# The slot softmax of a mixture-of-experts kernel computed in two halves of five tiles instead of once over ten

## The chip, the core and the metric

The kernel runs on one core of a Trainium2 chip. The metric is the device time of one execution in microseconds (us). The engines are TensorE (PE; its weight loads are listed apart as PEld), VectorE (DVE), ScalarE (ACT), GpSimd (POOL) and SyncE (SP). Each engine works through its own list of instructions in the order in which they are written, and the lists meet through semaphores.

## What is computed

The input x has 8 sequences of 512 tokens of width 128, so 4096 tokens or 32 tiles of 128. Three blocks follow each other, each on a layer-normalised input:

```
x = x + 0.5 * ffn(layernorm(x))       # first mixture of experts
x = x + ssm(layernorm(x))             # state-space layer over the sequence
x = x + 0.5 * ffn(layernorm(x))       # second mixture of experts

ffn(tokens):                          # 8 experts, F = 512, capacity 160
    probs = softmax(tokens @ gate_w)
    expert = argmax(probs)
    pos = rank of the token among those of its expert (kept if < 160)
    h = relu(expert_input @ w1[e])
    out[token] = probs[token, e] * (h @ w2[e])
```

Only 8 * 160 = 1280 slots exist, so most tokens leave a mixture-of-experts block unchanged. The whole softmax is needed for the tokens that hold a slot, since the chosen probability multiplies the output.

## The kernel before

**Two passes over the slots.** Each mixture of experts is a routing part (which token holds which slot) and a pass `slots(n)`, n = 0 and 1. The 1280 slots are 10 tiles of 128, and also 8 experts of 160. POOL fetches the token rows of the ten tiles with ten indirect transfers (L293) into `xg`, and at the end writes ten tiles of new rows `xnew` back with ten indirect transfers, the scatters (L302). In the first pass the scatters go to a scratch copy of x in memory (`x_scratch` in the profile), which one transfer of SP (L254) fills first, after the last fetch has landed; the first scatter waits for that fill (L299). In the second pass the rows are in `out` already and nothing has to be filled.

**The steps of a pass.** Three lists of step names (L228 to L234), one each for PE, DVE and ACT, set the order on each engine, and are the same for both passes. With i for the tile or the expert:

- `i` (tile): DVE takes mean and variance of the fetched rows and centres them (L605 to L607); PE turns the tile (L850); ACT copies it out of the bank (L386).
- `l`: PE multiplies the turned tile by the gate weights (L855). On DVE `l` is `half_prob`: it scales the logits by the inverse deviation and subtracts their maximum (L612 to L619). On ACT `g` takes the deviations (a Sqrt, L403) and then runs a dummy Exp, which makes ACT load the table of that function (L404), and `e` takes the exponentials (L407). On DVE `f` is `half_prob_end`: sum, reciprocal and the weight of each slot (L622 to L625). Before the change `l`, `g`, `e` and `f` each stand once on DVE and ACT, for all ten tiles together.
- `u` (expert): PE multiplies by w1 in two halves of two chunks (L868), ACT applies Relu to each half (L394).
- `d` (expert): PE multiplies by w2 (L879), DVE copies the result out (L634).
- `o` (tile): PE turns 128 columns of the results back to rows (L888), DVE multiplies by the weight and adds the fetched rows (`xnew`, L642).
- `x` on PE is filler matmuls (L758); `p` on DVE is a part of a table for the state-space layer, in the first pass only.

**Waits that matter here.** `u` needs its slots turned and copied, and the Relus of the expert before. `d` needs both Relus of its own expert. `o` needs the copies of all experts whose columns it turns (`experts_before`), and the row `o` two before to be done. On DVE `l` waits for the logits of PE; on ACT `e` waits for DVE's `l`; on DVE `f` waits for ACT's `e`. Logits and the turned rows share bank 2 (rows use 2 and 3 in turn), so the first row waits for `lg_r`.

**Between the passes.** When the ten scatters of the first pass have landed, SP loads the eight sequences `x1` (L258), PE runs filler matmuls (L940 and L942), and the state-space layer begins with the statistics of sequence 0 on DVE.

Of the kernel before, what the change touches and what calls it, by code (L numbers as in the profile page):

```python
# [5 lines left out]
def macaron_moe_ssm_kernel(nc, x_in, x_turned, a_params, b_w, c_w_turned, d_skip, gate_w, w1, w2,  # L6
# [37 lines left out]
    with ctx:  # L44
# [178 lines left out]
        def steps(text):  # L223
# [4 lines left out]
        pe_steps = steps("i0 x1 i1 x2 u0 i2 d0 i3 u1 i4 l0 l1 u2 i5 d1 i6 i7 l2 l3 l4 l5 u3 i8 i9 d2 l6 l7 l8 l9 "  # L228
                         "u4 o0 o1 d3 u5 o2 o3 d4 o4 u6 o5 d5 u7 o6 d6 o7 d7 o8 o9")

        dve_steps = steps("i0 i1 i2 i3 i4 d0 i5 i6 i7 i8 d1 i9 d2 l0 f0 o0 o1 d3 p7 "
                          "o2 o3 d4 p8 o4 o5 d5 o6 d6 o7 d7 o8 o9")

        act_steps = steps("i0 i1 u0 i2 i3 u1 i4 u2 i5 i6 i7 u3 i8 i9 g0 e0 u4 u5 u6 u7")  # L234
# [120 lines left out]
        def _(act):  # L355
# [27 lines left out]
            def slots(n):  # L383
# [14 lines left out]
                for kind, i in act_steps:  # L398
                    if kind == "i":
                        slot_in(i)  # L400
                    elif kind == "g":
                        act.wait_ge(centered, n * NS + NS)
                        nc.scalar.activation(gsd[:, :], gmv[:, :, 1], ACT.Sqrt, bias=eps[:, 0:1]).then_inc(gsd_r, 1)  # L403
                        nc.scalar.activation(table_load[:, 1:2], eps[:, 0:1], ACT.Exp)  # L404
                    elif kind == "e":
                        act.wait_ge(lg_r, n + 1)
                        nc.scalar.activation(pe_[:, :, :], lg[:, :, :], ACT.Exp).then_inc(pe_r, 1)  # L407
                    else:
                        relu(i)
# [43 lines left out]
        def _(dve):  # L453
# [148 lines left out]
            def slots(n):  # L602
# [7 lines left out]
                def half_prob():  # L610

                    dve.wait_ge(gsd_r, n + 1)  # L612
                    link(V.reciprocal(grs[:, :], gsd[:, :]))
                    dve.wait_ge(slot_logits, n + 1)
                    link(V.tensor_tensor(lg[:, :, :], bank[2][:, 0:NS * E].rearrange("p (t e) -> p t e", e=E),
                                         grs[:, :].unsqueeze(2).broadcast_to([P, NS, E]), ALU.mult))
                    link(V.reduce_max(lgx[:, :], lg[:, :, :], axis=AX))
                    V.tensor_tensor(lg[:, :, :], lg[:, :, :], lgx[:, :].unsqueeze(2).broadcast_to([P, NS, E]),
                                    ALU.subtract).then_inc(lg_r, 1)  # L619

                def half_prob_end():
                    dve.wait_ge(pe_r, n + 1)  # L622
                    link(V.reduce_sum(psm[:, :], pe_[:, :, :], axis=AX))
                    link(V.reciprocal(prc[:, :], psm[:, :]))
# [440 lines left out]
```

## Time and profile before

| | |
|---|---|
| median of 3 runs | 193.41 us (192.21 to 193.88) |
| the profiled execution: its own time | 192.6 us |
| its span, first to last instruction | 190.8 us |
| PE busy | 155.8 us (82%), of which filler matmuls 39.0 us |
| DVE busy | 111.6 us (58%) |
| POOL busy | 87.4 us (46%) |
| ACT busy | 56.7 us (30%) |
| mean granted TensorE clock | 0.907 of full speed |

The busy shares are means over stages with different limits. By the timeline the first pass over the slots runs from about 31 us (first fetch) to 69 us (last scatter), the state-space layer with the second routing from 70 to 152 us, and the second pass from 152 us to the end of the span. Of PE's two levels (1.2 and 2.4 GHz) the granted clock of 1.00 is the upper one and 0.50 the lower.

### The profile page before, as it was taken

To read this page: it belongs to the slowest core of one execution; us is meant where nothing else is said; L and a number is where in the kernel's file an instruction comes from. 1 tells how busy PE (TensorE), PEld (TensorE's weight loads), DVE (VectorE), ACT (ScalarE), POOL (GpSimd) and SP (SyncE) were. 2 spreads that over 40 slices of the span, in tenths; PEclk is the share of its full clock that TensorE was granted. 3 is DMA by queue.
4 is the path that set the end of the run, shared out by engine and by line. 5 is a ranking of instruction groups with operands and counts; after the bars stand their busy time and mean duration, and the time that the engine had idled before them with its cause. 6 is when DMAs were issued, how large, how long until landed. Compare 5 with 4: busy or idle time off the path is not lost. (4 is left out here: it accounts for less than half of the span.)

```text
span 190.8 us, 2723 instructions
## 1 busy us (share of the span) xinstructions
PE 155.8 (82%) x884; PEld 111.3 (58%) x884; DVE 111.6 (58%) x361; ACT 56.7 (30%) x136; POOL 87.4 (46%) x90
## 2 busy tenths in 40 slices
PE   6999699989996917976797787898699858999930
PEld 3134474589995402436486466387598416999920
DVE  1043957765774005484866979999965536635330
ACT  3311200145633003570744661621200002464300
POOL 2400004772027730559579779578120077503772
PEclk9999996999999985996999999799657996999995
DMA  5999900126601119500110110110100211200110
GB/s 145 350 355 325 304 9 15 41 55 220 247 3 57 57 46 293 132 0 2 55 55 3 55 55 0 55 39 20 56 1 0 58 40 43 55 0 17 43 55 28
DMA packets 17309, 16.16 MB, mean 85 GB/s; under 512 B 1520, under 2 KB 14448, under 8 KB 17264
## 3 DMA queue, kind: packets, MB, share of 16 engines
q1 hardware_dynamic: 15648, 13.11, 22.7%
q0 software_dynamic: 1280, 2.62, 4.8%
q10 hardware_dynamic: 368, 0.26, 0.5%
q8 instruction: 7, 0.11, 0.2%
q14 instruction: 6, 0.05, 0.1%
HBM read 12.59 MB, written 5.51 MB: 95 GB/s over the span
## 5 line engine op out<-in xcount | busy, mean ns | idle before, releaser
L758 PE MATMUL bank<-warm_in,ones_bf 128*128 128x512 bf16 x139 | 39.0, 425 | 7.4 <-DMA x<-x_scratch 5.2
L758 PEld LDWEIGHTS bank<-warm_in,ones_bf 128*128 128x128 bf16 x139 | 14.0, 109 | 28.2 <-issue 11.0
L293 POOL DMA_INDIRECT xg<-x,tok x10 | 10.2, 1019 | 25.7 <-DVE tok L598 22.9
L868 PE MATMUL bank<-xcT,w1s 128*128 128x160 f32 x128 | 21.6, 314 | 0.0
L340 POOL TENSOR_TENSOR zs<-z,st 128x512 f32<-128x512 f32 x8 | 14.2, 1769 | 16.2 <-DVE z L730 16.2
L879 PE MATMUL bank<-hT,w2s 128*128 128x160 f32 x128 | 20.6, 305 | 0.8 <-ACT hT L394 0.8
L868 PEld LDWEIGHTS bank<-xcT,w1s 128*128 128x128 f32 x128 | 18.7, 197 | 0.9 <-issue 0.5
L879 PEld LDWEIGHTS bank<-hT,w2s 128*128 128x128 f32 x128 | 18.3, 194 | 1.5 <-ACT hT L394 0.8
L935 PE MATMUL bank<-g,zc 128*128 128x128 f32 x56 | 12.7, 311 | 7.5 <-issue 4.6
L394 ACT ACTIVATE hT<-bank 128x320 f32<-128x320 f32 x32 | 13.7, 436 | 16.3 <-PE bank L868 14.9
L293 POOL DMA_INDIRECT xg<-out,tok x10 | 10.1, 1006 | 16.1 <-DVE tok L598 13.4
L935 PEld LDWEIGHTS bank<-g,zc 128*128 128x128 f32 x56 | 9.8, 219 | 12.9 <-issue 12.9
L302 POOL DMA_INDIRECT x_scratch<-xnew,tok x10 | 9.9, 988 | 14.7 <-DVE xnew L642 12.0
L386 ACT COPY xcT<-bank 128x128 f32<-128x128 f32 x20 | 4.9, 266 | 37.6 <-PE bank L850 37.6
L302 POOL DMA_INDIRECT out<-xnew,tok x10 | 9.9, 988 | 11.8 <-DVE xnew L642 9.9
L425 ACT ACTIVATE u<-x,snb,srs 128x128 f32<-128x128 f32 x32 | 13.2, 482 | 3.6 <-DVE snb L675 3.6
L317 POOL TENSOR_TENSOR ud<-u,dsk 128x512 f32<-128x512 f32 x8 | 10.1, 1266 | 8.1 <-ACT u L425 8.1
L660 DVE BATCH_NORM_STATS2 sstat<-x 128x6 f32<-128x128 f32 x32 | 6.9, 278 | 11.3 <-DMA x<-x_scratch 11.3
L936 PE MATMUL bank<-g,zs 128*128 128x128 f32 x56 | 11.8, 296 | 0.0
L634 DVE COPY eoT<-bank 128x160 f32<-128x160 f32 x16 | 5.2, 325 | 10.8 <-PE bank L879 10.8
L333 POOL TENSOR_TENSOR vb<-vq,st 128x512 f32<-128x512 f32 x8 | 10.1, 1268 | 2.6 <-ACT vq L434 2.6
L730 DVE TENSOR_TENSOR_SCAN z<-va,vb 128x512 f32<-128x512 f32 x8 | 10.7, 1339 | 0.1
(152 smaller groups left out, 281.8 us busy)
## 6 DMA issues: line engine op xcount, KB each, us to landing
xt<-x_turned SPq DMA_DIRECT2D x8, 256.0 KB, 5.7
w1s<-w SPq DMA_DIRECT2D x2, 1024.0 KB, 8.4
w2s<-w SPq DMA_DIRECT2D x8, 256.0 KB, 7.3
x<-x_scratch SPq DMA_DIRECT2D x8, 256.0 KB, 4.9
out<-x SPq DMA_DIRECT2D x8, 256.0 KB, 2.3
cl<-const_late SPq DMA_DIRECT2D x1, 256.0 KB, 5.4
ce<-const_early ACTq DMA_DIRECT2D x1, 254.0 KB, 4.6
xg<-x,tok POOLq DMA_INDIRECT x10, 2.6
```

Source lines behind the costliest of these rows:

```text
L293: pool.indirect_dma_start(xg[:, j, :], None, (x_rows, out_rows)[n], bass.IndirectOffsetOnAxis(ap=tok[:, j:j + 1], axis=0), bounds_check=T ...
L302: pool.indirect_dma_start((x1_dram, out_rows)[n], bass.IndirectOffsetOnAxis(ap=tok[:, j:j + 1], axis=0), xnew[:, j, :], None, bounds_check ...
L317: nc.gpsimd.tensor_tensor(ud[:, :, :], u[:, b % 2, :, :], dsk[:, :].unsqueeze(1).broadcast_to([P, TB, D]), ALU.mult).then_inc(ud_r, 1)
L340: nc.gpsimd.tensor_tensor(zs[:, b % 2, :], z[:, :], st[:, 0:SEQ], ALU.mult).then_inc(zs_r, 1)
L394: nc.scalar.activation(hT[:, e % 2, half * HC:(half + 1) * HC, :], bank[4 + half][:, 0:HC * CAP] .rearrange("p (c s) -> p c s", c=HC), ACT ...
L425: ins = nc.scalar.activation(u[:, b % 2, c, :], x1[:, b * TB + c, :], ACT.Identity, bias=snb[:, b % 2, c:c + 1], scale=srs[:, b % 2, c:c + 1])
L730: V.tensor_tensor_scan(z[:, :], va[:, :], vb[:, :], 0.0, ALU.add, ALU.add).then_inc(z_r, 1)
L758: M(bank[to][:, :], ones_bf[:, :], warm_in[:, :], start=True, stop=True)
L868: ins = M(bank[4 + half][:, c * CAP:(c + 1) * CAP], w1s[:, i, ch * P:(ch + 1) * P], xcT[:, i * CAP:(i + 1) * CAP], start=True, stop=True)
L879: ins = M(bank[6 + i % 2][:, 0:CAP], w2s[:, i, c, :], hT[:, i % 2, c, :], start=(c == 0), stop=(c == FC - 1))
L935: M(bank[6][:, cs], zc[:, b % 2, cs], g1[:, 0:D], start=True, stop=False)
L936: ins = M(bank[6][:, cs], zs[:, b % 2, cs], g2[:, 0:D], start=False, stop=True)
```

## The change

The ten tiles are split into two halves, tiles 0 to 4 and 5 to 9 (`SOFT`). Each of `l`, `g`, `e` and `f` stands twice on its engine, over five tiles; the logits of the second half go to bank 3 instead of bank 2. The three lists of steps are rewritten so that the weights of the first half are ready before the experts are half done, and rows `o` and their scatters start between the matmuls of experts 3 to 7. No arithmetic of the results changes.

```diff
--- before.py
+++ after.py
@@ -225,13 +225,15 @@
 
 
 
-        pe_steps = steps("i0 x1 i1 x2 u0 i2 d0 i3 u1 i4 l0 l1 u2 i5 d1 i6 i7 l2 l3 l4 l5 u3 i8 i9 d2 l6 l7 l8 l9 "
-                         "u4 o0 o1 d3 u5 o2 o3 d4 o4 u6 o5 d5 u7 o6 d6 o7 d7 o8 o9")
-
-        dve_steps = steps("i0 i1 i2 i3 i4 d0 i5 i6 i7 i8 d1 i9 d2 l0 f0 o0 o1 d3 p7 "
-                          "o2 o3 d4 p8 o4 o5 d5 o6 d6 o7 d7 o8 o9")
-
-        act_steps = steps("i0 i1 u0 i2 i3 u1 i4 u2 i5 i6 i7 u3 i8 i9 g0 e0 u4 u5 u6 u7")
+        pe_steps = steps("i0 x1 i1 x2 u0 i2 d0 i3 u1 l0 l1 i4 d1 l2 l3 l4 u2 i5 i6 d2 u3 o0 i7 o1 d3 i8 o2 u4 i9 o3 "
+                         "d4 l5 l6 l7 l8 l9 u5 o4 d5 u6 o5 d6 u7 o6 d7 o7 o8 o9")
+
+        dve_steps = steps("i0 i1 i2 i3 i4 d0 l0 i5 f0 d1 i6 d2 i7 o0 o1 i8 d3 o2 i9 o3 d4 l1 f1 o4 p7 d5 o5 "
+                          "p8 d6 o6 d7 o7 o8 o9")
+
+        act_steps = steps("i0 i1 u0 i2 i3 u1 i4 g0 u2 e0 i5 i6 u3 i7 i8 i9 u4 g1 e1 u5 u6 u7")
+
+        SOFT = [(0, 5), (5, NS)]
 
         block = ctx.enter_context(nc.Block())
 
@@ -399,12 +401,15 @@
                     if kind == "i":
                         slot_in(i)
                     elif kind == "g":
-                        act.wait_ge(centered, n * NS + NS)
-                        nc.scalar.activation(gsd[:, :], gmv[:, :, 1], ACT.Sqrt, bias=eps[:, 0:1]).then_inc(gsd_r, 1)
+                        j0, j1 = SOFT[i]
+                        act.wait_ge(centered, n * NS + j1)
+                        nc.scalar.activation(gsd[:, j0:j1], gmv[:, j0:j1, 1], ACT.Sqrt, bias=eps[:, 0:1])\
+                            .then_inc(gsd_r, 1)
                         nc.scalar.activation(table_load[:, 1:2], eps[:, 0:1], ACT.Exp)
                     elif kind == "e":
-                        act.wait_ge(lg_r, n + 1)
-                        nc.scalar.activation(pe_[:, :, :], lg[:, :, :], ACT.Exp).then_inc(pe_r, 1)
+                        j0, j1 = SOFT[i]
+                        act.wait_ge(lg_r, 2 * n + i + 1)
+                        nc.scalar.activation(pe_[:, j0:j1, :], lg[:, j0:j1, :], ACT.Exp).then_inc(pe_r, 1)
                     else:
                         relu(i)
 
@@ -607,33 +612,37 @@
                     ins = V.tensor_scalar(xc[:, j, :], xg[:, j, :], gmv[:, j, 0:1], None, ALU.subtract)
                     ins.then_inc(centered, 1)
 
-                def half_prob():
-
-                    dve.wait_ge(gsd_r, n + 1)
-                    link(V.reciprocal(grs[:, :], gsd[:, :]))
-                    dve.wait_ge(slot_logits, n + 1)
-                    link(V.tensor_tensor(lg[:, :, :], bank[2][:, 0:NS * E].rearrange("p (t e) -> p t e", e=E),
-                                         grs[:, :].unsqueeze(2).broadcast_to([P, NS, E]), ALU.mult))
-                    link(V.reduce_max(lgx[:, :], lg[:, :, :], axis=AX))
-                    V.tensor_tensor(lg[:, :, :], lg[:, :, :], lgx[:, :].unsqueeze(2).broadcast_to([P, NS, E]),
+                def half_prob(h):
+
+                    j0, j1 = SOFT[h]
+                    js, wd = slice(j0, j1), j1 - j0
+                    dve.wait_ge(gsd_r, 2 * n + h + 1)
+                    link(V.reciprocal(grs[:, js], gsd[:, js]))
+                    dve.wait_ge(slot_logits, 2 * n + h + 1)
+                    link(V.tensor_tensor(lg[:, js, :],
+                                         bank[2 + h][:, 0:wd * E].rearrange("p (t e) -> p t e", e=E),
+                                         grs[:, js].unsqueeze(2).broadcast_to([P, wd, E]), ALU.mult))
+                    link(V.reduce_max(lgx[:, js], lg[:, js, :], axis=AX))
+                    V.tensor_tensor(lg[:, js, :], lg[:, js, :], lgx[:, js].unsqueeze(2).broadcast_to([P, wd, E]),
                                     ALU.subtract).then_inc(lg_r, 1)
 
-                def half_prob_end():
-                    dve.wait_ge(pe_r, n + 1)
-                    link(V.reduce_sum(psm[:, :], pe_[:, :, :], axis=AX))
-                    link(V.reciprocal(prc[:, :], psm[:, :]))
-                    link(V.scalar_tensor_tensor(gscale[:, :], grs[:, :], 0.5, prc[:, :], ALU.mult, ALU.mult))
+                def half_prob_end(h):
+                    js = slice(*SOFT[h])
+                    dve.wait_ge(pe_r, 2 * n + h + 1)
+                    link(V.reduce_sum(psm[:, js], pe_[:, js, :], axis=AX))
+                    link(V.reciprocal(prc[:, js], psm[:, js]))
+                    link(V.scalar_tensor_tensor(gscale[:, js], grs[:, js], 0.5, prc[:, js], ALU.mult, ALU.mult))
 
                 for kind, i in dve_steps:
                     if kind == "i":
                         slot_in(i)
                     elif kind == "l":
-                        half_prob()
+                        half_prob(i)
                     elif kind == "d":
                         dve.wait_ge(eo_ps, n * E + i + 1)
                         V.tensor_copy(eoT[:, i * CAP:(i + 1) * CAP], bank[6 + i % 2][:, 0:CAP]).then_inc(eo_sb, 1)
                     elif kind == "f":
-                        half_prob_end()
+                        half_prob_end(i)
                     elif kind == "p":
                         if n == 0:
                             powers(i, i + 1)
@@ -852,9 +861,12 @@
                     elif kind == "l":
                         pe.wait_ge(slotT_sb, n * NS + i + 1)
                         pe.wait_ge(indexed, n + 1)
-                        ins = M(bank[2][:, i * E:(i + 1) * E], xcT[:, i * P:(i + 1) * P], gate[:, :],
-                                start=True, stop=True)
-                        if i == NS - 1:
+                        h = int(i >= SOFT[1][0])
+                        if i == SOFT[1][0]:
+                            pe.wait_ge(row_sb, n * NS + 4)
+                        ins = M(bank[2 + h][:, (i - SOFT[h][0]) * E:(i - SOFT[h][0] + 1) * E],
+                                xcT[:, i * P:(i + 1) * P], gate[:, :], start=True, stop=True)
+                        if i + 1 in (SOFT[0][1], SOFT[1][1]):
                             ins.then_inc(slot_logits, 1)
                     elif kind == "u":
                         if n == 0 and i % (E // 2) == 0:
@@ -882,7 +894,9 @@
                     else:
                         pe.wait_ge(eo_sb, n * E + min(E, experts_before(i)))
                         if i == 0:
-                            pe.wait_ge(lg_r, n + 1)
+                            pe.wait_ge(lg_r, 2 * n + 1)
+                        if i == SOFT[1][0]:
+                            pe.wait_ge(lg_r, 2 * n + 2)
                         if i >= 2:
                             pe.wait_ge(row_sb, n * NS + i - 1)
                         nc.tensor.transpose(bank[2 + i % 2][:, 0:P], eoT[:, i * P:(i + 1) * P], ident)\
```

Three places in the built programs show the move. Line numbers in the rows of the change are some lines higher than before. A row with x4 is four instructions alike.

The first place is DVE, in a pass over the slots, from the copy of expert 0 (`eoT`) on. BN_STATS, BN_AGGR and TENSOR_SCALAR are one tile's step `i`. Before:

```order
L634 COPY eoT<-bank 128x160
L605 BN_STATS gstat<-xg 128x6
L606 BN_AGGR gmv<-gstat 128x2
L607 TENSOR_SCALAR xc<-xg,gmv 128x128
L605 BN_STATS gstat<-xg 128x6
L606 BN_AGGR gmv<-gstat 128x2
L607 TENSOR_SCALAR xc<-xg,gmv 128x128
L605 BN_STATS gstat<-xg 128x6
L606 BN_AGGR gmv<-gstat 128x2
L607 TENSOR_SCALAR xc<-xg,gmv 128x128
```

With the change:

```order
L643 COPY eoT<-bank 128x160
L620 RECIPROCAL grs<-gsd 128x5
L622 TENSOR_TENSOR lg<-bank,grs 128x40
L625 TENSOR_REDUCE lgx<-lg 128x5
L626 TENSOR_TENSOR lg<-lg,lgx 128x40
L610 BN_STATS gstat<-xg 128x6
L611 BN_AGGR gmv<-gstat 128x2
L612 TENSOR_SCALAR xc<-xg,gmv 128x128
L632 TENSOR_REDUCE prob_sum<-prob_e 128x5
L633 RECIPROCAL prob_rc<-prob_sum 128x5
L634 SCALAR_TENSOR_TENSOR gscale<-grs,prob_rc 128x5
L643 COPY eoT<-bank 128x160
```

Before, tiles 5, 6 and 7 follow at once; now the four instructions of `l0` stand ahead of tile 5, and `f0` and the copy of expert 1 stand between tiles 5 and 6.

The second place is ACT in a pass, around tile 9 (the last `xcT` copy) and the functions that need a table. `hT` x2 is one expert's Relus. Before, from the Relus of expert 3:

```order
L394 ACTIVATE hT<-bank 128x320 x2
L386 COPY xcT<-bank 128x128 x2
L403 ACTIVATE gsd<-gmv,eps 128x10
L404 ACT_TABLE_LOAD
L404 ACTIVATE table_load<-eps 128x1
L407 ACTIVATE prob_e<-lg 128x80
L394 ACTIVATE hT<-bank 128x320 x8
```

With the change, from the Relus of expert 3:

```order
L396 ACTIVATE hT<-bank 128x320 x2
L388 COPY xcT<-bank 128x128 x3
L396 ACTIVATE hT<-bank 128x320 x2
L406 ACT_TABLE_LOAD
L406 ACTIVATE gsd<-gmv,eps 128x5
L408 ACT_TABLE_LOAD
L408 ACTIVATE table_load<-eps 128x1
L412 ACTIVATE prob_e<-lg 128x40
L396 ACTIVATE hT<-bank 128x320 x6
```

Before, two tiles' copies follow the Relus of expert 3, and one table load (Exp) stands ahead of expert 4. Now three copies (tiles 7, 8 and 9) stand ahead of the Relus of expert 4, and two table loads (Sqrt and again Exp) between experts 4 and 5; another Exp load stands earlier in the pass.

The third place is PE at the end of a pass, from the w1 matmuls (`w1s`) of expert 6 on; `w2s` marks the w2 matmuls. Before:

```order
L868 MATMUL bank<-xcT,w1s 128x160 x4
L888 MATMUL bank<-ce,eoT 128x128
L879 MATMUL bank<-hT,w2s 128x160 x4
L868 MATMUL bank<-xcT,w1s 128x160 x4
L888 MATMUL bank<-ce,eoT 128x128
L879 MATMUL bank<-hT,w2s 128x160 x4
L888 MATMUL bank<-ce,eoT 128x128
L879 MATMUL bank<-hT,w2s 128x160 x4
L888 MATMUL bank<-ce,eoT 128x128 x2
```

With the change:

```order
L880 MATMUL bank<-xcT,w1s 128x160 x4
L902 MATMUL bank<-ce,eoT 128x128
L891 MATMUL bank<-hT,w2s 128x160 x4
L880 MATMUL bank<-xcT,w1s 128x160 x4
L902 MATMUL bank<-ce,eoT 128x128
L891 MATMUL bank<-hT,w2s 128x160 x4
L902 MATMUL bank<-ce,eoT 128x128 x3
```

Before, the w1 matmuls of the next expert stand between an expert's w1 and its w2 matmuls. Now only one turned row stands there (the same holds for expert 5), and the row between the last two w2 groups is gone.

## Rows read from the trace of the kernel before

**Rows 1.** Chain of waits, second pass; columns: start us, us, what.

```profile
163.22 1.09 PE bank L868 x8
...
167.15 0.22 PE bank L850 x2
167.37 0.79 PE bank L855 x8
```

**Rows 2.** Timeline of POOL, second pass: start us, us, engine line op names xcount [idle before].

```profile
174.60 1.02 POOL L302 DMA_INDIRECT out<-xnew,tok  x1 [9.02 <-DVE xnew L642]
...
186.24 0.98 POOL L302 DMA_INDIRECT out<-xnew,tok  x1 [0.30 <-issue]
```

**Rows 3.** Timeline of POOL, first pass, first and last of ten scatters.

```profile
56.04 1.02 POOL L302 DMA_INDIRECT x_scratch<-xnew,tok  x1 [12.00 <-DVE xnew L642]
...
67.67 0.98 POOL L302 DMA_INDIRECT x_scratch<-xnew,tok  x1 [0.30 <-issue]
```

**Rows 4.** DMA issues on the page: names, queue, count, us to landing.

```profile
x_scratch<-x SPq DMA_DIRECT2D x1, 9.6
```

**Rows 5.** View of the tile x_scratch: duration ns, first and last start us.

```profile
L254 SPq DMA_DIRECT2D x_scratch<-x x1: 556/556/556, 45.6 to 45.6; - x1
```

**Rows 6.** Timeline of DVE, second pass.

```profile
163.39 0.28 DVE L605 BATCH_NORM_STATS2 gstat<-xg 128x6 f32<-128x128 f32 x1
...
163.93 0.38 DVE L607 TENSOR_SCALAR xc<-xg,gmv 128x128 f32<-128x128 f32 x1
...
171.56 0.24 DVE L615 TENSOR_TENSOR lg<-bank,grs 128x80 f32<-128x80 f32 x1 [0.41 <-PE bank L855]
...
172.69 0.23 DVE L623 TENSOR_REDUCE prob_sum<-prob_e 128x10 f32<-128x80 f32 x1 [0.34 <-ACT prob_e L407]
...
173.41 0.61 DVE L642 SCALAR_TENSOR_TENSOR xnew<-bank,gscale,xg 128x128 f32<-128x128 f32 x2
...
183.70 0.61 DVE L642 SCALAR_TENSOR_TENSOR xnew<-bank,gscale,xg 128x128 f32<-128x128 f32 x2 [0.42 <-PE bank L888]
```

**Rows 7.** Timeline of PE, second pass.

```profile
163.06 1.25 PE L868 MATMUL bank<-xcT,w1s 128*128 128x160 f32 x8
...
170.50 0.95 PE L855 MATMUL bank<-gate,xcT 128*128 128x8 f32 x8
...
181.66 1.26 PE L879 MATMUL bank<-hT,w2s 128*128 128x160 f32 x8
```

**Rows 8.** Timeline of ACT, second pass.

```profile
163.80 0.98 ACT L394 ACTIVATE hT<-bank 128x320 f32<-128x320 f32 x2 [0.28 <-PE bank L868]
...
170.03 0.33 ACT L403 ACTIVATE gsd<-gmv,eps 128x10 f32<-128x10 f32 x1
170.37 1.28 ACT L404 ACT_TABLE_LOAD   x1
171.67 0.20 ACT L404 ACTIVATE table_load<-eps 128x1 f32<-128x1 f32 x1
...
172.56 0.75 ACT L394 ACTIVATE hT<-bank 128x320 f32<-128x320 f32 x2
```

**Rows 9.** Timeline of PE between the passes.

```profile
61.62 6.00 PE L758 MATMUL bank<-warm_in,ones_bf 128*128 128x512 bf16 x27 [0.60 <-DVE xnew L642]
72.86 5.38 PE L758 MATMUL bank<-warm_in,ones_bf 128*128 128x512 bf16 x15 [5.25 <-DMA x<-x_scratch]
78.08 0.60 PE L925 MATMUL bank<-ce,u 128*128 128x128 f32 x4
```

**Rows 10.** Timeline of ACT between the passes, first normalised sequence.

```profile
74.97 1.65 ACT L425 ACTIVATE u<-x,snb,srs 128x128 f32<-128x128 f32 x4 [0.51 <-DVE snb L675]
```

**Rows 11.** Timeline of DVE, first pass, last two rows.

```profile
60.95 0.61 DVE L642 SCALAR_TENSOR_TENSOR xnew<-bank,gscale,xg 128x128 f32<-128x128 f32 x2 [0.42 <-PE bank L888]
```

**Rows 12.** Stretches of 1 us, PE: window, length, PE busy, PEclk, DMA, GB/s.

```profile
155.00:156.00 1.00, 0.00 (x0) 1.00 0.20 41
...
159.00:160.00 1.00, 1.00 (x5) 0.50 0.24 66
```

## The prediction

> **What bounds the kernel now.** I read the page's chain of waits first, then the timeline of each engine over the two passes on the slots. In the second pass the chain lies on PE without a gap from expert 1 on: an expert's w1 or w2 group takes 1.09 us, two turned tiles 0.22, four logit products 0.79 [rows 1]. At the end it crosses to DVE and POOL. The ten scatters start at 174.60 and the last at 186.24 [rows 2], which is 1.29 us for each; POOL is never out of work between them. The last two rows are done at 183.70 + 0.61 = 184.31 [rows 6]. A first scatter starts 0.85 us after its row is there: the first row is ready at 173.41 + 0.34 = 173.75, the scatter starts at 174.60 [rows 2, 6]. So scatter 8 could start at 184.04 + 0.85 = 184.89, and starts at 184.95: PE and POOL arrive together, and neither has slack. In the first pass it is different. The scatters run from 56.04 to 67.67 [rows 3], but the rows end at 60.95 + 0.61 = 61.56 [rows 11]. The first scatter starts 0.85 us after the fill has landed (45.6 + 9.6 = 55.2) [rows 4, 5]: there the fill sets the start, and up to 6 us of lateness of PE are partly hidden. The first pass is the second pass 122.75 us earlier (183.70 against 60.95 [rows 6, 11]), so one walk serves for both.
>
> **The change, step by step, at second-pass times.** It adds per pass seven small DVE instructions and two table loads, removes nothing, and moves steps. The arithmetic itself costs little; what counts is who now waits in line.
>
> *Tile 5 behind the logits.* Until expert 1's w1 group (starts 163.06 [rows 7]) nothing moves. Its Relus end at 163.80 + 0.98 = 164.78 [rows 8], so w2 of expert 1 runs 164.84 to 165.93, and the three logit products now put there 0.60 more, to 166.53. DVE can read logits 0.27 after the last is issued (170.50 + 0.79 + 0.27 = 171.56 [rows 1, 6, 7]), here at 166.80, and spends 0.79 on scaling, maximum and subtraction (to 172.35, the 0.34 before the sum at 172.69 being the exponentials [rows 6]; taken whole, though the columns are half). DVE takes its list in order, so tile 5, done at 163.39 to 164.2 before [rows 6], starts at 167.60 and is centred 0.92 later at the most (163.39 to 163.93 + 0.38), about 168.5. PE is through w1 of expert 2 at 167.65 and waits for tile 5: **0.8 us**.
>
> *Tile 6 behind the exponentials.* The exponentials stand on ACT behind the Relus of expert 2, which end at 168.25 (w1 start + 1.72, as 163.06 to 164.78 [rows 7, 8]); they are there at 168.45. DVE's sum, reciprocal and weight take 0.72 (172.69 to 173.41 [rows 6]), then comes the copy of expert 1, which was ready long ago, then tile 6, centred at about 170.3. PE has nothing between tiles 5 and 6 but the two turns: **1.7 us** more.
>
> *Experts 3 and 4.* Then w2 of expert 2 170.4 to 171.5, w1 of expert 3 to 172.6. Three short waits (tiles 7 and 8, w2 of expert 3 for its Relus) sum to 0.45; the first row is done at 173.30, the second at 173.6, so the first scatter moves from 174.60 to 174.15. Tile 9 is turned at 176.1, after w1 of expert 4 (174.7 to 175.8), but on ACT its copy stands ahead of the Relus of expert 4. These run from 176.5 to 177.25 (0.75 for two that wait together [rows 8]), and w2 of expert 4 starts at 177.3: **1.3 us** with tile 9's own wait.
>
> *The second half's table loads.* Then the Sqrt load, Sqrt, Exp load and dummy: 1.28 + 0.33 + 1.28 + 0.2 = 3.1, to 180.3. The logits of tiles 5 to 9 are issued at 178.4 to 179.4, read at 179.65, ready for ACT at 180.45; so the loads are just hidden by the logit chain here. Exponentials and the Relus of expert 5 behind them end at 181.4, where w1 of expert 5 ended at 180.5 and one turned row is all that covers: **0.9 us**. Here the trace and a rule differ. A load takes 1.28 us and the dummy starts 0.02 after it; Sqrt ends at 170.36 and the load starts at 170.37 [rows 8]. The Trainium skill ("ScalarE: Activation LUTs", *What ACT_TABLE_LOAD costs*) adds a drain of about 1.38 us to the 1.28, some 2.66 us per switch, and its section *Table sets: the hidden batching unit* asks to do all exponentials together, then all square roots; by an estimate from that page the three loads of a pass would cost some 3 us more than the sum here. The row has no such drain and is taken.
>
> *Tail.* Experts 5, 6 and 7 now have their w2 right behind their own w1: start to start 1.72 + 0.05 against 1.09 + 0.11, so **0.56 us** for each of experts 6 and 7 (expert 5's is in the 0.9). One wait of 0.42 before the last w2 group goes. Walked on: w2 of expert 7 starts at 187.15; from its start to the last row it is 184.31 - 181.66 = 2.65 [rows 6, 7], so the last row is at 189.8, against 184.31: **+5.5 us** on PE. On POOL: row 6 at 187.14 and its scatter at 187.99; row 7 at 189.03, scatter at 189.88, then 191.17 and 192.46, against 186.24 [rows 2]: **+6.2 us**. What follows the last scatter keeps its length.
>
> *First pass.* The same walk: rows 0 to 4 are back before 59.1, so scatters 0 to 4 keep their places behind the fill. Row 6 is at 64.39, its scatter at 65.24; row 7 at 66.28, scatters 7 to 9 at 67.13, 68.42 and 69.71, against 67.67 [rows 3]: **+2.0 us**. The two p steps on DVE lie between rows and fall in its idle time.
>
> *PE's clock.* After an idle stretch the granted clock was 0.50 where it had been 1.00 [rows 12]. With the level down, the 15 fillers between the passes took 5.38 us, where 27 at the upper level took 6.00, so 15 would take 3.33 [rows 9]: a fall costs from 0 to 2.05. In each pass the waits for tiles 5 and 6 leave PE idle for 2.5 us out of 2.7, while the idle stretch around 155.5 was followed by a fall by 159 [rows 12]. I take one fall in the two passes, at 2.05 less the 0.35 of short waits that it swallows: **+1.7**, ends 0 and +4.1. Between the passes the reverse: the 27 fillers start with the last row, at 61.6 + 5.5 = 67.1, end at 73.1, and the first sequence lands at 72.86 + 2.0, so PE is idle 1.8 us instead of 5.25 [rows 9]. If the level holds, the turning of sequence 0 is no longer held by fillers and starts when it is normalised (74.97 + 1.65 = 76.62, plus 2.0) instead of at 78.08 + 2.0 [rows 9, 10]: **-1.4**, ends 0 and -1.4. I take -1.4, since 1.8 us is a third of the idle time after which the fillers were slow.
>
> Sum: 2.0 + 6.2 + 1.7 - 1.4 = +8.5. On the profiled execution (192.6, span 190.8) that is 201.1; the median shown is 0.8 above that execution, so **201.9 us**.
>
> **The rivals.**
> - *The waits are smaller.* DVE and ACT reach the shared steps earlier than my walk, or the first pass is hidden whole by the fill, or no level falls: half of the sum to three quarters, 196 to 199 us. For: the first pass has 6 us between its last row and last scatter. Against: each wait is a matter of order on one engine, not of speed.
> - *The levels fall in both passes and the relief does not come*: 2.0 + 6.2 + 3.4 = 11.6, 205 us. For: idle of this length was followed by a fall before.
> - *A table switch is longer than the load shows.* The exponentials and expert 5's Relus come 1.38 us later for each of two loads ahead of them, less than 0.25 of cover: 2.5 us, and the first load adds 0.65 ahead of tile 6; with both passes +6.3: 208 us. Against: the rows of the load have no gap on either side.
> - *It works as a pipeline and is faster.* If the first half's weights are ready when DVE comes to them, tile 5 and 6 don't wait, and POOL's line of ten scatters decides: it starts 0.45 earlier, and the 0.42 before the last w2 group is gone; with the relief between the passes that is 0.45 + 1.4 = 1.9, 191.5 us. It decides only where `l0` on DVE is reached after 166.8; by the rows it is reached near 163.5. Without the relief the time is 193, no change.
>
> **How the numbers follow.** A measurement of this kernel can tell about 1% (1.9 us) from no change. Chances: my forecast (199 to 204 us) 0.62, smaller waits 0.14, both falls 0.11, longer switches 0.03, no change 0.06, faster 0.04. The range 196.5 to 205.5 holds the first three nearly whole, about 0.85, and its ends are the sum without falls and with a third of the waits gone, and with both falls and no relief. Slower by over 1%: 0.90; within 1%: 0.06; faster: 0.04.
>
> **What would show it.** In the profile of the changed kernel PE idles for VectorE's centring (tiles 5 and 6) some 2.5 us in each pass; DVE waits for the logits and for the exponentials; ACT has two table loads more per pass, 1.28 us each; the w2 groups of experts 4 to 7 wait for Relus; scatters of the second pass have gaps after the fourth. It would be wrong if PE ran through expert 2 to 7 without gaps, if the scatters of the second pass stayed in one line, or if the last row came within 2 us of its place before.

## The result, and the profile after

The changed kernel takes 200.59 us (median of 10 runs, 198.18 to 203.09) against 192.36 us of the kernel before on the same chips (10 runs). The medians differ by 8.2 us, and the ratio is 1.0415 with a 95% interval of 1.037 to 1.046, which is 8.0 us on 192.36; the sum in the prediction said 8.5. Medians here and below are over all runs of a kernel, while ratios leave out its slower executions, so the two can differ a little. The profiled execution of the changed kernel took 198.54 us with a span of 196.7 and was among its quickest; against the profiled execution before (192.6, 190.8) it is 5.9 us longer. Where a part of the difference between 5.9 and 8.2 lies is told below.

The scatters of the second pass, from the timeline of POOL (start us, us, engine, line, operation, names, count, idle before), answer to [rows 2]:

```profile
173.45 1.01 POOL L304 DMA_INDIRECT out<-xnew,tok  x1 [8.61 <-DVE xnew L651]
...
177.35 0.98 POOL L304 DMA_INDIRECT out<-xnew,tok  x1 [0.30 <-issue]
182.02 0.98 POOL L304 DMA_INDIRECT out<-xnew,tok  x1 [3.69 <-DVE xnew L651]
184.62 0.98 POOL L304 DMA_INDIRECT out<-xnew,tok  x1 [1.62 <-DVE xnew L651]
187.59 0.98 POOL L304 DMA_INDIRECT out<-xnew,tok  x1 [1.99 <-DVE xnew L651]
189.59 0.98 POOL L304 DMA_INDIRECT out<-xnew,tok  x1 [1.02 <-DVE xnew L651]
...
192.16 0.98 POOL L304 DMA_INDIRECT out<-xnew,tok  x1 [0.30 <-issue]
```

The first scatter is indeed earlier, 173.45 against 174.60. Four go in line, then POOL waits for rows 4, 5, 6 and 7, and the last starts at 192.16 against 186.24. The first four scatters got ahead and then had nothing to do.

Where the rows were late is in the timeline of PE in the same pass (L859 turns a tile, L880 is w1, L891 is w2). The whole pass lies 0.75 us earlier than before (w1 of expert 1 at 162.31 against 163.06 in [rows 7]):

```profile
162.31 1.25 PE L880 MATMUL bank<-xcT,w1s 128*128 128x160 f32 x8
...
165.86 1.33 PE L880 MATMUL bank<-xcT,w1s 128*128 128x160 f32 x8
167.58 0.33 PE L859 MATMUL bank<-ce,xc 128*128 128x128 f32 x1 [0.38 <-DVE xc L612]
169.60 0.33 PE L859 MATMUL bank<-ce,xc 128*128 128x128 f32 x1 [1.70 <-DVE xc L612]
169.77 1.26 PE L891 MATMUL bank<-hT,w2s 128*128 128x160 f32 x8
...
172.64 1.35 PE L891 MATMUL bank<-hT,w2s 128*128 128x160 f32 x8
...
176.78 1.35 PE L891 MATMUL bank<-hT,w2s 128*128 128x160 f32 x8 [0.92 <-ACT hT L396]
...
180.89 1.35 PE L891 MATMUL bank<-hT,w2s 128*128 128x160 f32 x8 [0.45 <-ACT hT L396]
...
183.86 1.35 PE L891 MATMUL bank<-hT,w2s 128*128 128x160 f32 x8 [0.42 <-ACT hT L396]
...
186.82 1.35 PE L891 MATMUL bank<-hT,w2s 128*128 128x160 f32 x8 [0.42 <-ACT hT L396]
```

The two turns of tiles 5 and 6 end an idle time each, named after VectorE's centring; from expert 4 on each w2 group waits for ScalarE's Relus. The idle time given in a bracket is shorter than the gap between starts, since the matmuls' ends are modelled. Why tiles 5 and 6 are late stands in the timeline of DVE:

```profile
164.60 0.19 DVE L620 RECIPROCAL grs<-gsd 128x5 f32<-128x5 f32 x1 [1.88 <-ACT gsd L406]
166.12 0.20 DVE L622 TENSOR_TENSOR lg<-bank,grs 128x40 f32<-128x40 f32 x1 [1.32 <-PE bank L867]
...
166.70 0.28 DVE L610 BATCH_NORM_STATS2 gstat<-xg 128x6 f32<-128x128 f32 x1
...
167.83 0.20 DVE L632 TENSOR_REDUCE prob_sum<-prob_e 128x5 f32<-128x40 f32 x1 [0.30 <-ACT prob_e L412]
...
168.72 0.28 DVE L610 BATCH_NORM_STATS2 gstat<-xg 128x6 f32<-128x128 f32 x1
```

DVE stands 1.88 us for the deviations and 1.32 for the logits before tile 5 may start (at 166.70; before the change it started at 163.39, [rows 6]), and tile 6 starts behind sum, reciprocal, weight and a copy, at 168.72. VectorE is idle and blocked at once.

Three stretches add up to the 5.9 us of the two traces, taken from the first fetch, the last scatter and the first statistics on `x1` in each:

| stretch | before | changed | difference |
|---|---|---|---|
| start to first fetch | 31.10 | 30.75 | -0.35 |
| first pass, first fetch to last scatter | 36.57 | 39.05 | +2.48 |
| last scatter to first sequence in place | 5.17 | 5.29 | +0.12 |
| state-space layer and routing, to the second first fetch | 79.94 | 76.93 | -3.01 |
| second pass, first fetch to last scatter | 33.46 | 40.14 | +6.68 |

### The profile page after: what moved, and what is told of

It is laid out like the page before. It is cut to its first block and busy times, and to the rows that moved or that the text cites. A ratio compares the mean times of both kernels' runs of the same rounds, so it can differ in the third digit from the quotient of the medians.

```text
span 196.7 us, 2751 instructions
## 1 busy us (share of the span) xinstructions
PE 157.5 (80%) x884; PEld 109.9 (56%) x884; DVE 113.5 (58%) x375; ACT 63.5 (32%) x146; POOL 87.6 (45%) x90
## 5 line engine op out<-in xcount | busy, mean ns | idle before, releaser
L767 PE MATMUL bank<-warm_in,ones_bf 128*128 128x512 bf16 x139 | 36.5, 404 | 3.8 <-DMA x<-x_scratch 1.8
L767 PEld LDWEIGHTS bank<-warm_in,ones_bf 128*128 128x128 bf16 x139 | 13.5, 105 | 22.9 <-issue 8.1
L891 PE MATMUL bank<-hT,w2s 128*128 128x160 f32 x128 | 21.9, 314 | 5.3 <-ACT hT L396 4.3
L891 PEld LDWEIGHTS bank<-hT,w2s 128*128 128x128 f32 x128 | 18.3, 194 | 8.9 <-ACT hT L396 7.0
L880 PE MATMUL bank<-xcT,w1s 128*128 128x160 f32 x128 | 21.4, 312 | 0.0
L880 PEld LDWEIGHTS bank<-xcT,w1s 128*128 128x128 f32 x128 | 18.7, 196 | 0.9 <-issue 0.5
L949 PE MATMUL bank<-g,zc 128*128 128x128 f32 x56 | 11.5, 288 | 7.0 <-issue 4.2
L949 PEld LDWEIGHTS bank<-g,zc 128*128 128x128 f32 x56 | 8.8, 197 | 12.1 <-issue 12.1
L859 PE MATMUL bank<-ce,xc 128*128 128x128 f32 x20 | 6.3, 317 | 7.1 <-DVE xc L612 6.9
L739 DVE TENSOR_TENSOR_SCAN z<-va,vb 128x512 f32<-128x512 f32 x8 | 11.4, 1420 | 0.1
L950 PE MATMUL bank<-g,zs 128*128 128x128 f32 x56 | 11.2, 282 | 0.0
```

What stands on the lines that cost most here:

```text
L739: V.tensor_tensor_scan(z[:, :], va[:, :], vb[:, :], 0.0, ALU.add, ALU.add).then_inc(z_r, 1)
L767: M(bank[to][:, :], ones_bf[:, :], warm_in[:, :], start=True, stop=True)
L880: ins = M(bank[4 + half][:, c * CAP:(c + 1) * CAP], w1s[:, i, ch * P:(ch + 1) * P], xcT[:, i * CAP:(i + 1) * CAP], start=True, stop=True)
L891: ins = M(bank[6 + i % 2][:, 0:CAP], w2s[:, i, c, :], hT[:, i % 2, c, :], start=(c == 0), stop=(c == FC - 1))
L949: M(bank[6][:, cs], zc[:, b % 2, cs], g1[:, 0:D], start=True, stop=False)
L950: ins = M(bank[6][:, cs], zs[:, b % 2, cs], g2[:, 0:D], start=False, stop=True)
```

## Experiments

Each kernel ran beside the kernel before on the same chip, with 6 to 12 runs, the one with more table loads with 4 and the repeat of the changed kernel with one. Theory A: the order of the new lists makes the engines wait for each other (VectorE at tiles 5 and 6, ScalarE at expert 4, TensorE in the tail, the matmuls of experts 5 to 7), and in the first pass the fill hides a part. Theory B: the splitting itself and the additional table loads cost the time.

**VectorE's order alone.**

```diff
-dve: i0 i1 i2 i3 i4 d0 l0 i5 f0 d1 i6 d2 i7 o0 ...
+dve: i0 i1 i2 i3 i4 d0 i5 i6 l0 d1 i7 f0 d2 o0 ...
```

> The changed kernel with one edit on VectorE: tiles 5 and 6 are centred ahead of the first half's logits, and its sums come behind tile 7. If the place of those steps in VectorE's list is the cause of the 2.5 us of idle TensorE before the w2 matmuls of expert 2, that group starts 2.1 us earlier in each pass, the second pass ends 2.1 us earlier, the first about 2 us earlier (its last scatter near 67.7), and the time is about 4 us under the changed kernel: 196.5 (ratio 1.021 to the kernel before). Rival: the extra table loads and the two small softmax chains are the cost, so the idle time only moves to the next wait for ScalarE, and the time stays within 1 us of 200.6.

Measured: 196.34 us, ratio 1.020 (1.010 to 1.031). From first fetch to last scatter the second pass takes 190.55 - 152.37 = 38.18 us against 40.14, the first 37.13 against 39.05: 2.0 and 1.9 us less. The interval lies below that of the changed kernel (1.037 to 1.046). Half of the loss is the place of two steps, `l0` and `f0`, in VectorE's list.

**TensorE's tail alone.**

```diff
-pe: ... u5 o4 d5 u6 o5 d6 u7 o6 d7 o7 o8 o9
+pe: ... u5 o4 u6 d5 o5 u7 d6 o6 d7 o7 o8 o9
```

> The changed kernel with one edit on TensorE: in the tail the w1 group of the next expert stands again between an expert's w1 and w2 groups (experts 5 to 7). If the w2 groups wait for their own expert's Relus, 0.6 us three times, the last w2 group starts 1.7 us earlier in each pass and the time falls by about 3.4 us to 197.2 (ratio 1.025). Rival: POOL's line of scatters sets the end, and an earlier last row gains nothing: 200.6.

Measured: 197.56 us, ratio 1.036 (1.027 to 1.045). From w2 of expert 4 to w2 of expert 7 it is 185.83 - 177.31 = 8.52 us, where it was 186.82 - 176.78 = 10.04: 1.5 less in each pass instead of 1.7. The passes are shorter by as much, 37.60 and 38.64 us against 39.05 and 40.14. The median fell by 3.0, but the ratio by only 0.005 (1.0 us), and its interval overlaps that of the changed kernel: the gain of 1.5 in a pass is seen in the trace, its worth in the whole time is not measured well.

**ScalarE's order alone.**

```diff
-act: ... i7 i8 i9 u4 g1 e1 u5 u6 u7
+act: ... i7 i8 u4 i9 g1 e1 u5 u6 u7
```

> The changed kernel with one edit on ScalarE: the Relus of expert 4 stand ahead of the copy of tile 9 instead of behind it. The w2 group of expert 4 starts 0.9 us earlier in each pass; the two table loads start earlier as well, so that the 0.9 is kept: about 1.8 us less, 198.8 (ratio 1.033). Rival: the table loads behind it take up the gain (their chain ended within 0.1 us of the logits before), and only 0 to 0.3 us is left: 200.4.

Measured: 199.48 us, ratio 1.042 (1.033 to 1.051): by the median 1.1 under the changed kernel, by the ratio the same, and by the interval not to be told from it. The trace shows the step itself: w2 of expert 4 starts 177.48 - 175.70 = 1.78 us after its w1 instead of 176.78 - 174.08 = 2.70, and from w2 of expert 3 to w2 of expert 7 it is 13.29 instead of 14.18, so the 0.9 is kept. The passes are 0.7 and 0.6 us shorter (38.34 against 39.05, 39.58 against 40.14). In the second one TensorE's clock fell behind tiles 5 and 6 and not at the start of the pass, which takes back 0.3 (below).

**The three edits together.**

> The changed kernel with the three edits together: VectorE's tiles 5 and 6 ahead of the first logits, ScalarE's Relus of expert 4 ahead of tile 9's copy, TensorE's tail as before. If the order is the whole cause and the three prices add (4.3, 1.1 and 3.0 us by the runs so far), the time is 192.3 (ratio 0.998); first pass bound by the fill again. Rival: another wait of the new lists (ScalarE's loads before expert 5) shows up once the others are gone: 194 to 196.

Measured: 192.76 us, ratio 0.994 (0.988 to 0.999). With the order undone in three places the loss is gone from the total, though the halves and all table loads are still there. But the passes are not as before: the second takes 185.03 - 149.28 = 35.75 us against 33.46, so the rival has a part; the shorter middle part (77.70 against 79.94) and first pass (35.33 against 36.57, where the fill landed earlier) pay for it. What is left stands around expert 5. The w2 group of expert 4 starts 21.85 us after the first fetch (before the change 22.36), that of expert 5 26.95 (before 24.75). Between them TensorE now has ten logit products and the w1 groups of experts 5 and 6; for Relus behind the second half's loads it stands idle 0.27 us only, so most of this is work that stands later in the list, and not the loads.

**The split with the lists of before.** Both halves stand where the one stood, and one Exp load serves both:

```diff
-dve: ... i9 d2 l0 f0 o0 o1 ...          act: ... i8 i9 g0 e0 u4 ...
+dve: ... i9 d2 l0 l1 f0 f1 o0 o1 ...    act: ... i8 i9 g0 g1 e0 e1 u4 ...
```

> The softmax in two halves, but with the lists of steps of the kernel before (both halves back to back where the one stood, one Exp load for both). It prices the split apart from the new order. The rows of the second pass start 0.7 to 1.3 us later, since the second chain of small VectorE instructions stands ahead of them, and POOL's line of scatters there has no slack; in the first pass the fill hides it: +1.0 us, 193.7 (ratio 1.005). If the split were the cause of the loss, the time would be near 200.

Measured: 193.48 us, ratio 1.001 (0.997 to 1.006). The first scatter of the second pass starts 22.24 us after the first fetch against 21.82, and the pass takes 33.88 against 33.46. The split costs 0.4 us in that pass and nothing that the total shows, so theory B falls for the split. The additional table loads are not in this kernel; the three edits together keep them all and lose nothing in the total.

**Two more table loads.** Behind the second half's Exp a dummy Sqrt and a dummy Exp were added on ScalarE.

```diff
+ if i == 1:
+     nc.scalar.activation(table_load[:, 2:3], eps[:, 0:1], ACT.Sqrt)
+     nc.scalar.activation(table_load[:, 3:4], eps[:, 0:1], ACT.Exp)
```

> The changed kernel with one more Sqrt and Exp (two more table loads) on ScalarE behind the second half's own, in each pass. The loads ended within 0.1 us of the logits they wait for, so nearly all of it lies on the path: 2 * (1.28 + 0.2 + 0.02) = 3.0 us per pass if the load costs what its row shows, 6.0 in all, 206.5 (ratio 1.072). By the Trainium skill (ScalarE: Activation LUTs, What ACT_TABLE_LOAD costs) there would be some 1.4 us more for each switch, 5.5 us more in all, 212.

Measured: 213.0 us, ratio 1.108 (1.098 to 1.118), where the load as its row shows it gave 206.5. It is close to the 212 estimated from the Trainium skill's price for a switch ("ScalarE: Activation LUTs", *What ACT_TABLE_LOAD costs*), but not for that reason. The timeline of ACT, first pass, shows what a switch takes:

```profile
58.45 1.28 ACT L408 ACT_TABLE_LOAD   x1
59.74 0.20 ACT L408 ACTIVATE table_load<-eps 128x1 f32<-128x1 f32 x1
59.95 1.28 ACT L410 ACT_TABLE_LOAD   x1
61.25 0.20 ACT L410 ACTIVATE table_load<-eps 128x1 f32<-128x1 f32 x1
61.45 1.28 ACT L411 ACT_TABLE_LOAD   x1
62.75 0.20 ACT L411 ACTIVATE table_load<-eps 128x1 f32<-128x1 f32 x1
```

From load to load it is 1.50 us, with the dummy in it: the two added switches cost 3.0 us, and no drain is seen. Another part of the loss is on PE in the same pass:

```profile
63.78 2.50 PE L894 MATMUL bank<-hT,w2s 128*128 128x160 f32 x8 [3.22 <-ACT hT L396]
66.08 2.34 PE L883 MATMUL bank<-xcT,w1s 128*128 128x160 f32 x8
...
68.94 1.35 PE L894 MATMUL bank<-hT,w2s 128*128 128x160 f32 x8 [0.31 <-ACT hT L396]
```

After 3.2 us of idle time two groups take 2.50 and 2.34 us instead of 1.35 and 1.25: the granted clock had fallen to the lower level (0.50 from 62 to 68 us). The first pass, first fetch to last scatter, is 45.35 us against 39.05 (+6.3), 3.0 for the loads and the rest mostly this fall and another after tiles 5 and 6. The second pass is 45.42 us against 40.14 (+5.3), with the same two falls but none at its start. The middle part is 79.55 against 76.93 in these two traces: in the second routing the granted clock stays at 0.50 from 144 to 163 us, where in the first trace it did so from 138 to 144. Why it stayed down so long no run tells.

**The changed kernel once more.**

> The changed kernel once more, for a second trace. In its first trace TensorE's granted clock did not fall after the waits for tiles 5 and 6. If such a fall comes in some executions, the gap from the w2 group of expert 2 to that of expert 3 is 4.3 to 4.5 us in one or both passes instead of 2.9; the time is then 200 to 202, against 198.5 for the first trace's execution.

Measured: 199.79 us, one execution. In its second pass, timeline of PE, w2 of experts 0, 2 and 3:

```profile
159.39 1.35 PE L891 MATMUL bank<-hT,w2s 128*128 128x160 f32 x8 [0.42 <-ACT hT L396]
...
168.15 1.71 PE L891 MATMUL bank<-hT,w2s 128*128 128x160 f32 x8
169.65 2.34 PE L880 MATMUL bank<-xcT,w1s 128*128 128x160 f32 x8
...
172.52 1.35 PE L891 MATMUL bank<-hT,w2s 128*128 128x160 f32 x8
```

Stretches of this trace, PE (window, length, PE busy, granted clock, DMA share, GB/s):

```profile
165.00:167.00 2.00, 0.91 (x6) 1.00 0.11 33
167.00:169.00 2.00, 1.01 (x7) 0.95 0.00 0
169.00:171.00 2.00, 2.00 (x10) 0.50 0.00 0
```

From w2 of expert 2 to w2 of expert 3 it is 4.37 us against 172.64 - 169.77 = 2.87 in the first trace: the clock fell right after the waits for tiles 5 and 6, at a price of 1.5 us there. Over the traces that keep these waits, the first of the changed kernel has no such fall, this one and those of the tail and of ScalarE's edit have one in the second pass, the doubled switch has one in each pass, and the changed kernel with the early fill has one in each pass (4.34 and 4.54 us). The waits are the same in every execution; whether the level falls behind them is not.

In the second pass this 1.5 us is nearly all offset. The first trace has its fall at the start of the pass instead, as the kernel before has it ([rows 12]): its granted clock is 0.50 from 159 to 161 us, and the groups of expert 0 are slow:

```profile
157.79 2.23 PE L880 MATMUL bank<-xcT,w1s 128*128 128x160 f32 x8
...
160.55 1.81 PE L891 MATMUL bank<-hT,w2s 128*128 128x160 f32 x8 [0.31 <-ACT hT L396]
```

In the five traces with a fall behind tiles 5 and 6 of the second pass there is none at its start, and w2 of expert 0 takes 1.35 us. The repeat reaches w2 of expert 2 16.40 us after the first fetch, the first trace after 17.75. So a fall there is mostly one that came later, not one more: with the early fill the second pass takes 40.46 us against 40.14. In the first pass there is no such offset (40.62 against 39.05). What makes the repeat's second pass longer, 41.67 us, is another fall before w2 of expert 5, 1.4 us over the rest of the pass:

```profile
178.95 2.38 PE L880 MATMUL bank<-xcT,w1s 128*128 128x160 f32 x8
...
181.86 1.64 PE L891 MATMUL bank<-hT,w2s 128*128 128x160 f32 x8 [0.31 <-ACT hT L396]
```

**More fillers in the kernel before.**

```diff
-            keep_warm(27)
+            keep_warm(48)
```

> The kernel before with 48 filler matmuls instead of 27 on TensorE between the passes, so that it idles some 0.6 us instead of 5.2 before the first sequence lands. If the late first pass gave the changed kernel back time through TensorE's clock, this gives it without the lateness: the turning of sequence 0 starts 1.4 us earlier, the second scan's start up to 2.2 us earlier, 190.9 us (ratio 0.992, between 0.985 and 0.995). Rival: the shorter middle part of the changed kernel has another cause: no change, ratio 1.00.

Measured: 190.29 us, ratio 0.990 (0.981 to 0.998). The timeline of PE has the fillers without a break (61 of 63 stand in the records), where [rows 9] had 5.25 us of idle time and then 5.38 us for 15 of them:

```profile
65.02 13.54 PE L758 MATMUL bank<-warm_in,ones_bf 128*128 128x512 bf16 x61 [0.82 <-DVE xnew L642]
78.42 0.66 PE L925 MATMUL bank<-ce,u 128*128 128x128 f32 x4
```

The first sequence was in place at 74.59, so its turning starts 3.83 us later, against 78.08 - 72.84 = 5.24 before. In the changed kernel it is 78.92 - 75.09 = 3.83 too. The rest of the shorter middle part comes as well: the second scan starts 7.75 us behind the first (8.57 before, 7.68 in the changed kernel), and the middle part takes 77.04 us against 79.94, 2.9 us less of the 3.0. The total gained 1.7 us by the medians. (In this trace the first fetch is also 3.1 us later and the two passes are 1.4 and 1.2 us shorter than in the first one; no run ties that to the fillers.) In the changed kernel the late end of the first pass did the same, and its fillers ran nearly up to the next transfer:

```profile
67.35 6.00 PE L767 MATMUL bank<-warm_in,ones_bf 128*128 128x512 bf16 x27 [0.45 <-DVE xnew L651]
75.12 3.41 PE L767 MATMUL bank<-warm_in,ones_bf 128*128 128x512 bf16 x15 [1.76 <-DMA x<-x_scratch]
78.92 0.66 PE L939 MATMUL bank<-ce,u 128*128 128x128 f32 x4 [0.40 <-ACT u L430]
```

**The kernel before with an early fill.**

```diff
-            sp.wait_ge(d_gather[NS - 1], 16)
             sp.dma_start(x1_dram, x_rows).then_inc(d_fill, 16)
```

> The kernel before with one edit on SyncE: the fill of the scratch copy isn't held back until the tenth fetch has landed; it is issued right behind the weights. If the fill sets the start of the first pass's scatters, the first scatter starts at about 51.9 instead of 56.0 and the last at 63.5 instead of 67.7, and the time falls by 4 us (188.3, ratio 0.978), less if the fill slows the fetches. Rival: the first scatter waits for its row and ScalarE's or VectorE's work, not for the fill: no change.

Measured: 186.35 us, ratio 0.971 (0.963 to 0.979), the quickest version of all. In its trace the routing ran later (first fetch 34.34), so its POOL rows are read from there:

```profile
34.34 1.19 POOL L292 DMA_INDIRECT xg<-x,tok  x1 [26.44 <-DVE tok L597]
...
55.21 1.02 POOL L301 DMA_INDIRECT x_scratch<-xnew,tok  x1 [7.93 <-DVE xnew L641]
...
66.86 0.98 POOL L301 DMA_INDIRECT x_scratch<-xnew,tok  x1 [0.30 <-issue]
```

First fetch to first scatter is 20.87 us instead of 24.94, and to the last 32.52 instead of 36.57: the 4 us expected. The 2 us beyond lie in two places of the trace: the middle part is 1.1 us shorter (78.87 against 79.94), since the first sequence lands 1.1 us after the fillers and its turning follows 3.8 us later as above, and the second pass is 1.2 us shorter (32.22 against 33.46), since TensorE's clock did not fall at its start (w2 of expert 0 takes 1.35 us instead of 1.77). No run tells whether the second comes from the edit.

**The changed kernel, and the three edits, with the early fill.**

> The changed kernel with the early fill. In its first pass scatters 5 to 9 go by their rows, not by the fill, so the early fill moves the first scatter (to 51.5) but not the last: 200.4, ratio 1.04, no gain from an edit that gave the kernel before 6 us. Rival: the fill also slowed the pass by its transfers, and the gain of 4 to 6 us comes here too: 195.

Measured: 200.32 us, ratio 1.034 (1.028 to 1.040), where the changed kernel had 200.59 and 1.0415: at most a little gained from the edit that gave the kernel before 6 us. The first scatter starts 21.96 us after the first fetch instead of 23.60, but before each of the fifth to the eighth POOL waits for a row, as it did before the edit: in the changed kernel the rows set the end of the first pass.

> The three edits and the early fill. If the halves are of use once the fill doesn't hold the first pass, rows and scatters start with the first half's weights and the time is under that of the kernel before with the early fill alone: 185.5 (ratio 0.965). If the last row sets the end in both passes, the two are the same: 186.4 (0.970).

Measured: 191.38 us, ratio 0.991 (0.986 to 0.995), 5 us slower than the kernel before with the early fill. My expectation was wrong. The timeline of POOL in the first pass:

```profile
49.29 1.01 POOL L303 DMA_INDIRECT x_scratch<-xnew,tok  x1 [5.50 <-DVE xnew L650]
...
53.21 0.98 POOL L303 DMA_INDIRECT x_scratch<-xnew,tok  x1 [0.30 <-issue]
56.91 1.12 POOL L303 DMA_INDIRECT x_scratch<-xnew,tok  x1 [2.72 <-DVE xnew L650]
59.44 1.13 POOL L303 DMA_INDIRECT x_scratch<-xnew,tok  x1 [1.41 <-DVE xnew L650]
...
65.59 0.98 POOL L303 DMA_INDIRECT x_scratch<-xnew,tok  x1 [0.30 <-issue]
```

The halves do what they are meant to: the first scatter starts 18.43 us after the first fetch (30.86) instead of 20.87. But scatter 4 waits for its row, which on VectorE stands behind the second half's softmax, scatter 5 again, and the last is 34.73 us after the first fetch instead of 32.52. In this order they win 2.4 us at the head of the line and still end it 2.2 later. The second pass is 3.5 us longer than in the other kernel's trace (35.76 against 32.22), of which 1.2 are the fall of the clock at its start that the other trace lacks.

## Why the prediction was right, point by point

The mechanism was right: the waits come where they were walked, and undoing the order in three places takes the loss away. That the total came within 0.3 us (8.5 against 8.2) is partly luck. In the first trace the two passes lost 1.0 us more than forecast, the 1.7 for the clock in the passes is not there, and the relief between the passes is 1.6 larger; with 0.2 less elsewhere that leaves 5.9. The other 2.3 up to the difference of the medians vary between executions, and only a part of them is seen in a trace.

- **Tiles 5 and 6.** Walked: w2 of expert 2 at 170.4, 169.65 with this trace's shift of 0.75; measured 169.77. VectorE's edit alone gave back 2.0 and 1.9 us. The idle time walked at 2.5 us is 2.1 by the profile's brackets (0.38 and 1.70).
- **Experts 3 and 4.** Walked 177.3 for w2 of expert 4 (176.55 shifted), measured 176.78. The copy of tile 9 ahead of the Relus cost the 0.9 us that ScalarE's edit took away.
- **Table loads.** Walked as just hidden. In the trace the second half's dummy ends at 179.65 + 0.20 = 179.85 and the logits at 179.72 + 0.20 = 179.92. A load takes 1.28 us, then the next instruction runs 0.01 to 0.02 later. The longer switch is not shown by any row, also where two more were added; that total came near the Trainium skill's figure through TensorE's clock in the passes and the longer middle part.
- **Tail.** Walked: last row at 189.8 (189.05 shifted), last scatter at 192.46 (191.71). Measured 189.63 and 192.16. From one w2 group to the next with its w1 between it is 2.97 us (180.89 to 183.86) against 1.09 + 1.77 = 2.86 walked, 0.1 more for each. Together +6.7 us in the pass against +6.2 forecast.
- **First pass.** +2.0 forecast, +2.5 measured. How late the fill lands differs between executions: 9.6 us after its start in the first trace of the kernel before, 8.3 in that with more fillers, whose first pass takes 35.20 us instead of 36.57, so the +2.5 could as well be +3.9. That the fill hid the rest is shown by the early fill, which moves the last scatter of the kernel before by 4 us and leaves the changed kernel's time nearly as it is. Against a kernel with the early fill the change would cost 12 to 14 us (ratios 1.034 against 0.971, medians 200.32 against 186.35).
- **TensorE's clock in the passes.** One additional fall at 1.7 was forecast. The first trace has none: its second pass has the fall at the start that the kernel before has too. The walk did not see that a fall behind tiles 5 and 6 can stand in place of that one, at 0.3 us in sum. Additional falls are in the repeat (before expert 5, 1.4 us) and in the first pass with the early fill (1.6 us). The term differs between executions, and is a part of why the medians differ by 8.2 where the two profiled executions differ by 5.9; how often each kernel has such a fall is not measured.
- **Between the passes.** -1.4 forecast for the turning of sequence 0, and the 5.24 us became 3.83. The term was sized too small: the middle part is 3.0 us shorter in the first trace. The timelines put the rest in the same layer: the second scan, 8.57 us behind the first before (83.42 to 91.99), is 7.68 behind it now (84.31 to 91.99), with the fall of the clock at 87 us moved to 90, and a last 0.9 in the routing, where it fell at 135 us before and at 137 now. How the level would stand later in the program was not in my walk. 48 fillers in the kernel before bring the same without the change: 2.9 us of the middle part in its trace, 1.7 in the median.

Of the rivals, the pipeline that is faster failed at the point named: `l0` on VectorE was reached at about 162.7 (behind expert 0's copy) and held for the deviations until 164.60 and for the logits until 166.12. The rival of the smaller waits was given 196 to 199 us for half to three quarters of the sum. That is counted from the profiled 192.6, without the 0.8 up to the median that the other sums have (with it, 197.7 to 199.8); the lower end of the range lacks the 0.8 as well.

## What to carry to other kernels

When a step is moved ahead in an in-order list, price what it now holds up, not what it computes: here seven small instructions of 0.2 us each cost 2 us in a pass, because the next two tiles stood behind their waits. Starting a serial line (ten scatters of 1.29 us) earlier is worth nothing unless its last item is earlier too, and where another transfer holds its start, that is the cheaper edit (2.9% for one wait removed). A wait on TensorE may also be followed by the lower clock level; look in more than one trace whether that fall is one more or one that has moved, before a single microsecond is put down to a cause.

## What the runs showed of the hardware

- A first scatter starts 0.85 us after its row is done when POOL was idle (173.75 to 174.60 before the change), while a queued one follows the last by 1.29 us; in the gaps after the change nearly as much, 0.80 us, is paid again for each scatter that waits (row 4 done at 181.22, scatter at 182.02).
- An ACT_TABLE_LOAD takes 1.28 us between neighbours 0.01 to 0.02 us away, with no drain, three in a row as well.
- Idle time of about 2.1 us (by the profile's brackets, with one turned tile in it) was followed by the lower TensorE level in some executions and not in others of the same kernel; at that level a group of w1 or w2 takes 2.3 to 2.5 us instead of 1.25 to 1.35. In the second pass the level fell either at the start or behind this idle time in each of the six traces that have it, never at both.
